# Gated attention and LoRA feed-forward kernel: x1's row statistics move from the second stage to the first, and the load and store queue is reordered

### Which function is being tuned?

```python
def attn(xn, ctx, Wq, Wk, Wv, Wskip):          # xn (16, 256, 2048), ctx (16, 256, 512)
    q = einsum('oc,bcn->bon', Wq, xn); k = einsum('oc,bcm->bom', Wk, ctx); v = einsum('oc,bcm->bom', Wv, ctx)
    attention = softmax(einsum('bcn,bcm->bnm', q, k) / 16, axis=-1)
    return einsum('oc,bcn->bon', Wskip, xn) + einsum('bnm,bcm->bcn', attention, v)

def ffn(xn, A, Bm, W, bias, lw):                # W (2048, 2048), A (8, 16, 2048), Bm (8, 2048, 16)
    h = einsum('bsd,nrd->nbsr', xn, A)
    lora = einsum('nbsr,nor->bso', h, Bm * (2 * lw)[:, None, None])
    return einsum('bsd,od->bso', xn, W) + bias + lora

x1  = x  + tanh(g_xattn) * attn(layernorm(x), ctx, Wq, Wk, Wv, Wskip)
out = x1 + tanh(g_ffn)   * ffn(layernorm(x1), A, Bm, W, bias, lw)     # layernorm over the last axis, 2048
```

### What was edited?

Statistics: every step of the first stage after the first few takes one `bn_stats` of the x1 piece that the step before finished, and `sum_aggregate` closes a batch's statistics at m = 4 of the next batch; only batch 15 is closed in the second stage, after its first quad. `row_stats` is gone, and `prepare` uses the steps k = 3, 4, 5, 7, 8 in both halves. GpSimd forms all sums of a first-half job earlier among its additions. Accumulators: each job's 2 x 2048 columns are loaded and stored as four areas of 1024 columns with a semaphore each, instead of two rows. Queue: `load_xh` is issued one job earlier, W's pair 3 is requested ahead of `turn_x(0)`, and pair 5 is requested block by block as each area of the last first-half job is stored.

```diff
+        def load_w_part(eng, n, blk):
+            p, h, kk = n // 4, n // 2 % 2, n % 2
+            oi, ki = blk // 2, blk % 2
+            o0, d0 = 1024 * oi + CH * h, 1024 * p + CH * ki + 256 * kk
+            eng.dma_start(w_in[:, n % 2, blk, :, :], w[o0:o0 + CH, d0:d0 + 256].rearrange("(t p) d -> p t d", p=P)
+                          ).then_inc(s_wq_in[n % 2], 16)
...
                             load_x(b + 2, q)
                         if m == 3 and b + 2 < B:
...
                             rstd_of(b + 1)
-                        if g == LAG + STEPS + 3:
-                            pool.wait_ge(s_vare2, 1)
-                            nc.gpsimd.tensor_tensor(rstd2[:, 0, :], vare2[:, :], minus_half[:, 0:CT],
+                        if m == 5 and b > 0:
+                            pool.wait_ge(s_vare2, b)
+                            nc.gpsimd.tensor_tensor(rstd2[:, b - 1, :], vare2[:, :], minus_half[:, 0:CT],
...
                                                        in1=x1, op0=ALU.mult, op1=ALU.add).then_inc(s_x1, 1)
                     def sum_stats(n):
-                        q, ct = divmod(n, CT)
+                        b, i = divmod(n, STEPS)
+                        q, ct = divmod(i, CT)
                         dve.wait_ge(s_x1, n + 1)
-                        nc.vector.bn_stats(stats2[:, ct, q, :], xb[:, 0, ct, q * CH:(q + 1) * CH]
+                        nc.vector.bn_stats(stats2[:, ct, q, :], xb[:, b % 3, ct, q * CH:(q + 1) * CH]
                                            ).then_inc(s_stats2, 1)
-                    def sum_aggregate():
-                        dve.wait_ge(s_stats2, STEPS)
+                    def sum_aggregate(b):
+                        dve.wait_ge(s_stats2, STEPS * (b + 1))
+                        if b > 0:
+                            dve.wait_ge(s_rstd2, b)
                         nc.vector.tensor_copy(idle_dve[:, :], minus_half[:, 0:1])
                         for ct in range(CT):
-                            nc.vector.bn_aggr(mv2[:, 0, ct, :], stats2[:, ct, :, :].rearrange("p q s -> p (q s)")
+                            nc.vector.bn_aggr(mv2[:, b, ct, :], stats2[:, ct, :, :].rearrange("p q s -> p (q s)")
                                               ).then_inc(s_aggr2, 1)
-                        dve.wait_ge(s_aggr2, CT)
-                        nc.vector.tensor_scalar(vare2[:, :], mv2[:, 0, :, 1], EPS, 2.0 ** (-2 * U2_EXP),
+                        dve.wait_ge(s_aggr2, CT * (b + 1))
+                        nc.vector.tensor_scalar(vare2[:, :], mv2[:, b, :, 1], EPS, 2.0 ** (-2 * U2_EXP),
                                                 ALU.add, ALU.mult).then_inc(s_vare2, 1)
                     def bt_quarter(k):
...
                             stats_of(n // STEPS, n % STEPS)
+                        if g >= LAG + 2 and g <= NG:
+                            sum_stats(g - LAG - 2)
                         if g < NG:
                             row_sum(g)
...
+                        if m == 4 and 0 < b < B:
+                            sum_aggregate(b - 1)
                         if b == B - 1:
                             if m == 0:
...
                             if m == 6:
                                 dve.wait_ge(s_scanned, SCANS)
                                 nc.vector.tensor_reduce(fmax[:, 2:3], wabs[:, :], AX.X, ALU.max).then_inc(s_fmax, 1)
-                        if LAG < g <= LAG + STEPS:
+                        if g >= NG and g >= LAG + 1:
                             sum_stats(g - LAG - 1)
-                        if g == LAG + STEPS + 1:
-                            sum_aggregate()
                         if g == NG + 1:
                             ffn_scale()
...
             s_xh_in = sem("s_xh_in")
-            s_acc_in = [[sem(f"s_acc_in{i}{r}") for r in range(CT)] for i in range(2)]
-            s_stored = [[sem(f"s_stored{i}{r}") for r in range(CT)] for i in range(2)]
+            s_acc_in = [[sem(f"s_acc_in{i}{r}") for r in range(4)] for i in range(2)]
+            s_stored = [[sem(f"s_stored{i}{r}") for r in range(4)] for i in range(2)]
...
                         sp.dma_start(u32n[:, :, :, :].rearrange("p r i c -> p r (i c)"),
                                      x1_rows[b, :, :, 1024 * p:1024 * (p + 1)]).then_inc(s_xh_in, 16)
-                    def load_acc(job, r):
+                    def load_acc(job, at):
                         p, b = divmod(job, B)
+                        r, oi = at
                         if job >= 2:
-                            sp.wait_ge(s_stored[job % 2][r], 16 * (job // 2))
-                        sp.dma_start(xr[:, job % 2, r, :], (acc_tiles if p else x1_tiles)[b, r, :, :]
-                                     ).then_inc(s_acc_in[job % 2][r], 16)
-
-                    def store(job, r):
+                            sp.wait_ge(s_stored[job % 2][2 * r + oi], 16 * (job // 2))
+                        cols = slice(1024 * oi, 1024 * oi + 1024)
+                        sp.dma_start(xr[:, job % 2, r, cols], (acc_tiles if p else x1_tiles)[b, r, :, cols]
+                                     ).then_inc(s_acc_in[job % 2][2 * r + oi], 16)
+
+                    def store(job, at):
                         p, b = divmod(job, B)
-                        if r == 0:
-                            sp.wait_ge(s_ev, ev_of(job, 5, 1))
+                        r, oi = at
+                        if at in ((1, 1), (1, 0)):
+                            sp.wait_ge(s_add, add_of(job, 4 if oi else 6, 1))
                         else:
-                            sp.wait_ge(s_add, add_of(job, 6, 1))
-                        if p:
+                            sp.wait_ge(s_ev, ev_of(job, 5 if oi else 1, 1))
+                        if p and r == oi:
                             sp.wait_ge(s_bias, 4 * b + 3 + r)
-                        sp.dma_start((out_tiles if p else acc_tiles)[b, r, :, :], xr[:, job % 2, r, :]
-                                     ).then_inc(s_stored[job % 2][r], 16)
+                        cols = slice(1024 * oi, 1024 * oi + 1024)
+                        sp.dma_start((out_tiles if p else acc_tiles)[b, r, :, cols], xr[:, job % 2, r, cols]
+                                     ).then_inc(s_stored[job % 2][2 * r + oi], 16)
...
                         turn(job, slice(6, 7), slice(2, 3), 6, 3)
                         turn(job, slice(4, 6), slice(0, 2), 7, 2)
+                    def load_w_again():
+                        for at in AREAS:
+                            sp.wait_ge(s_stored[1][2 * at[0] + at[1]], 16 * (B // 2))
+                            load_w_part(sp, 5, 2 * at[0] + at[1])
+                        for n in (6, 7):
+                            sp.wait_ge(s_unit, 8 * (n - 1))
+                            load_w_pair(sp, n)
+                        sp.wait_ge(s_unit, 8 * 7)
+                        for at in AREAS:
+                            load_acc(B, at)
+                        sp.wait_ge(s_unit, 8 * 8)
+                        sp.dma_start(biasg[:, :], bias.rearrange("(a n) -> a n", a=1).to_broadcast([P, O])
+                                     ).then_inc(s_bias_in, 16)
+
                     load_xh(0)
-                    sp.wait_ge(s_unit, 8)
-                    load_w_pair(sp, 2)
+                    for n in (2, 3):
+                        sp.wait_ge(s_unit, 8 * (n - 1))
+                        load_w_pair(sp, n)
                     turn_x(0)
-                    sp.wait_ge(s_unit, 16)
-                    load_w_pair(sp, 3)
                     turn_y(0)
                     load_xh(1)
                     sp.wait_ge(s_unit, 24)
-                    for r in range(CT):
-                        load_acc(0, r)
+                    for at in AREAS:
+                        load_acc(0, at)
                     sp.wait_ge(s_unit, 32)
                     load_a_half(sp, 1)
                     for job in range(JOBS):
+                        if job > 0:
+                            store(job - 1, AREAS[3])
                         if job == B:
-                            load_w_pair(sp, 5)
-                            sp.wait_ge(s_unit, 32 + 8)
-                            load_w_pair(sp, 6)
-                            sp.wait_ge(s_unit, 32 + 16)
-                            load_w_pair(sp, 7)
-                            sp.wait_ge(s_unit, 32 + 24)
-                            for r in range(CT):
-                                load_acc(B, r)
-                            sp.wait_ge(s_unit, 32 + 32)
-                            sp.dma_start(biasg[:, :], bias.rearrange("(a n) -> a n", a=1).to_broadcast([P, O])
-                                         ).then_inc(s_bias_in, 16)
-                        if 0 < job < JOBS - 1:
-                            load_xh(job + 1)
+                            load_w_again()
                         if job == B - 1:
-                            for r in range(CT):
```

(84 more changed lines are left out.)

### What does the profiler show before the change?

One profiled execution on the slowest core, in us unless ns is written; L12 is line 12 of the kernel. 1 busy time (PEld: TensorE's weight loads), 2 busy tenths in 40 slices (PEclk: granted clock), 3 DMA queues, 4 the chain that ended last, 5 costly groups with the idle time before them and its releaser, 6 DMA issues.

```text
span 2360.0 us, 28275 instructions
## 1 busy us (share of the span) xinstructions
PE 2216.1 (94%) x10208; PEld 1025.4 (43%) x10208; DVE 1565.8 (66%) x2701; ACT 905.1 (38%) x1589; POOL 966.0 (41%) x715
## 2 busy tenths in 40 slices
PE   4999999999999899979898998988989999999998
PEld 2444444444444444444343443433344444444443
DVE  4887777877777676667566565575566665655753
ACT  3777776777777676451101111011152111111110
POOL 1121211211221111264334344343458876877775
PEclk7999999999999999989999999999999999999999
DMA  4677777877777967454655646546566677677673
GB/s 126 164 180 172 175 182 171 179 180 174 180 176 173 190 149 196 134 165 125 188 169 153 207 122 182 179 133 189 168 200 189 170 212 213 175 207 201 175 224 95
DMA packets 606379, 409.76 MB, mean 174 GB/s; under 512 B 522784, under 2 KB 540192, under 8 KB 589600
## 3 DMA queue, kind: packets, MB, share of 16 engines
q1 hardware_dynamic: 601632, 391.18, 62.6%
q10 hardware_dynamic: 4608, 16.78, 2.6%
HBM read 181.41 MB, written 100.66 MB: 120 GB/s over the span
## 4 chain that ended last, share of the span: by engine, by line
PE 26%; issue 11%; DMA 9%; POOL 6%; DVE 4%; SPq 2%; ACT 1%; POOLq 0%; DVEq 0%; ACTq 0%
DMA xr<-x_scratch 7%; POOL xr L1078 3%; PE ps_a L1362 2%; PE ps_b L1364 2%; PE ps_a L1364 2%; PE ps_b L1362 2%; PE ps_b L1363 2%; PE ps_a L1363 2%; PE ps_c L1364 2%; PE ps_c L1362 2%; PE ps_c L1363 2%; DVE u32n L1264 1%; PE ps_d L1364 1%; PE ps_d L1363 1%; PE ps_d L1362 1%
## 5 line engine op out<-in xcount | busy, mean ns | idle before, releaser
L1078 POOL TENSOR_TENSOR xr<-xr,run 128x512 f32<-128x512 f32 x256 | 346.2, 1366 | 363.7 <-DVE run L1280 328.1
L1179 ACT ACTIVATE un<-u32n 128x512 f16<-128x512 f32 x192 | 115.4, 625 | 831.1 <-DVE u32n L1264 537.9
L358 POOL TENSOR_TENSOR ul<-u,uh 128x512 f16<-128x512 f32 x128 | 155.8, 1221 | 645.6 <-ACT uh L421 535.6
L753 PE MATMUL ps_s<-pt,vh 128*128 128x512 f16 x1024 | 308.6, 383 | 12.4 <-issue 12.4
L1269 DVE TENSOR_TENSOR un<-u32n,un 128x512 f16<-128x512 f32 x192 | 261.5, 1380 | 72.3 <-ACT un L1179 66.6
L440 ACT ACTIVATE pf<-ps_e,nbias,e_scale 128x512 f32<-128x512 f32 x256 | 198.9, 777 | 193.7 <-DVE nbias L584 193.7
L1362 PE MATMUL ps_a<-wc,uc 128*128 128x512 f16 x512 | 205.7, 402 | 65.8 <-DMA uc<-un 65.2
L576 DVE TENSOR_REDUCE nmax<-ps_e 128x1 f32<-128x512 f32 x256 | 175.5, 685 | 87.9 <-PE ps_e L753 87.8
L601 DVE SCALAR_TENSOR_TENSOR pn<-pf,rinv,pn 128x512 f16<-128x512 f32 x256 | 180.9, 748 | 69.6 <-ACT pn L450 68.3
L1363 PE MATMUL ps_a<-wc,uc 128*128 128x512 f16 x512 | 205.0, 400 | 0.0
L1364 PE MATMUL ps_a<-wc,uc 128*128 128x512 f16 x512 | 204.3, 399 | 0.0
(11 more groups left out here) (170 smaller groups left out, 4008.9 us busy)
## 6 DMA issues: line engine op xcount, KB each, us to landing
xb<-in_x SPq DMA_DIRECT2D x64, 512.0 KB, 5.5
x_scratch<-xb SPq DMA_DIRECT2D x64, 512.0 KB, 4.2
u32n<-x_scratch SPq DMA_DIRECT2D x32, 1024.0 KB, 8.8
xr<-x_scratch SPq DMA_DIRECT2D x32, 1024.0 KB, 10.4
acc_scratch<-xr SPq DMA_DIRECT2D x32, 1024.0 KB, 5.7
xr<-acc_scratch SPq DMA_DIRECT2D x32, 1024.0 KB, 10.4
out<-xr SPq DMA_DIRECT2D x32, 1024.0 KB, 5.1
wscan<-in_L_ffn_W ACTq DMA_DIRECT2D x32, 512.0 KB, 4.1
```

The lines of the kernel that those rows point to most:

```text
L358: nc.gpsimd.tensor_tensor(ul[:, ct, cols], u32[:, ct, :], uh[:, ct, cols], ALU.subtract).then_inc(s_ul, 1)
L753: ins = nc.tensor.matmul(dst, lhs, rhs, start=first and n == 0, stop=last and n == len(ops) - 1)
L1078: nc.gpsimd.tensor_tensor(o, o, run[:, h, :], ALU.add).then_inc(s_add, 1)
L1179: nc.scalar.activation(un[:, SLOT[i], 0, :], operand(i), ACT.Copy).then_inc(s_uhi, 1)
```

### How long did it take before?

| what | value |
|---|---|
| time, median of 3 | 2362.38 us (2361.98 to 2363.13) |
| profiled execution | 2361.84 us, span 2360.0 us |
| TensorE matmul busy | 2216.1 us, 94% |
| VectorE, GpSimd, ScalarE busy | 1565.8, 966.0, 905.1 us |
| mean granted TensorE clock | 0.968 of full speed |

### Faster or slower?

Faster: a run takes 5.0% less time than it did.

The changed kernel takes 2243.86 us (median of 4, 2239.37 to 2247.47) against 2362.33 us before: ratio 0.9497, 95% interval 0.9480 to 0.9515, 118.5 us less. The profiled execution, 2247.47 us, is the slowest of the four; its span is 114.3 us shorter than the one before.

A forecast was written before the change was run, and what follows sets the result against it. TensorE was taken to bound the kernel, losing almost wholly in the first half of the jobs. 2362 - 94 (jobs) - 12 (W) - 1 (last store) + 4 (first stage, batch 15) = 2259 us, range 2249 to 2277.

The forecast's parts named there:

- the statistics left the jobs: First half of the jobs: TensorE's 15 waits for transposed operands, 65.2 us, come from VectorE's row wait and statistics before normalising.
- The size of this term: First half of the jobs: at the second half's matmul rate 91 us are lost, about 3 more at both ends; 94 us gained.
- a hunk of the change had no term in the sum: Start of the kernel: the prediction's sum has no term for GpSimd's one-element addition left out for batch 0.
- Mis-sized: the quads of W: W's pairs: two waits of 15.6 us, 12 us of it gained as pairs 3 and 5 go out differently.
- closing batch 15: Among the quads: closing batch 15's statistics there was charged 2 us.
- Mis-sized: the first stage: First stage: one statistic of 680 ns in each 6.5 us step, charged 2 us.
- The idea that lighter steps around the full one take up its overrun: First stage: the fullest step, 6.20 of 6.50 us busy, would be 0.4 us over, with lighter steps around it.
- end, forecast 1: End of the kernel: the shorter last store gives about 1 us.
- The rival that fell: First stage: statistic delays every step, 87 us plus 52 us of clock, about 2394 us; chance of slower 0.02.

### Why was the prediction wrong in size and right in direction?

The kernel went from 2362.33 to 2243.86 us. The forecast was 2259 us, with a range of 2249 to 2277 us.

**Main cause, as forecast: the statistics left the jobs.** The forecast was that TensorE would no longer wait once a job for transposed operands, which came late because VectorE waited for the accumulator rows and took the statistics ahead of normalising. A job of the first half lasted 42.7 us before (from 1080.26 to 1678.28 us, 14 jobs) and 36.3 us after: 94.4 of the 114.3 us between the two traces lie in this half. With the statistics moved and nothing else changed in the second stage it lasted 37.2 us, and that kernel took 2290.5 us, 74 us less than the one before on its chip. Preparing from k = 3 as well took it to 2270.0 us, with no such wait left. So of 6.4 us a job, 5.5 us were due to the statistics and 0.9 us to the late start of the preparation. VectorE waited some 5 us a job for the accumulator rows (62.9 us in 12 jobs), and ran four pairs of statistics of 1.3 us between the evictions; an eviction that stands behind the wait in the program ran only after it. The normalisation began 5.0 us earlier in the job with both gone (26.8 us into it for 31.8). Which of the two, the wait or the statistics' own 5.1 us, made the delay is not shown.

**The size of this term was right.** It was read as 94 us, from the rate of matmuls in the two halves (2445 in 619.7 us, 2497 in 540 us), waits and clock together. The first half shortened by 94.4 us (675.2 to 580.8 us). The waits alone were 65.2 us; a sum of waits would have missed the other 29. Nearly all of these are clock: after 14 of the 15 waits matmuls start 0.43 us apart instead of 0.21, 124 of them in all, which makes 27 us. In the trace of the kernel before, after a wait of 4.52 us the matmuls start 0.43 us apart, twice the 0.215 us of later ones, for six matmuls, and the granted clock of the half was 0.94. These are the levels 1.2 and 2.4 GHz: 512 columns at either make 0.427 and 0.213 us. Behind one wait, of 2.57 us, no matmul was slow.

```profile
1122.90 0.61 PE L1362 MATMUL ps_a<-wc,uc 128*128 128x512 f16 x1 [4.52 <-DMA uc<-un]
1123.30 0.64 PE L1363 MATMUL ps_a<-wc,uc 128*128 128x512 f16 x1
1123.72 0.63 PE L1364 MATMUL ps_a<-wc,uc 128*128 128x512 f16 x1
...
1125.71 0.38 PE L1363 MATMUL ps_a<-wc,uc 128*128 128x512 f16 x1
1125.92 0.38 PE L1364 MATMUL ps_a<-wc,uc 128*128 128x512 f16 x1
```

The Trainium skill says so too in "TensorE: Matmul & The Clock Gate", section "HAM oscillation — how this bites in real kernels": a tile of work that follows a long wait for data starts at the low clock, each time anew. This trace agrees for 14 of its 15 waits (2.6 to 6.2 us); with waits of 0.7 us, in the two kernels with the late preparation and no statistics in the jobs, the granted clock was 1.00 over the same stretch.

**Step that failed: a hunk of the change had no term in the sum.** The change also leaves out, for batch 0, a one-element addition on GpSimd between two partition_all_reduce (in `ctx_max`; the excerpt of the diff under "The change" does not show it). The forecast put this at nothing, without a reason. In the kernel before, GpSimd sat idle 10.06 us ahead of the addition and 5.87 us ahead of the next partition_all_reduce, though each ran for less than 0.4 us, and what follows hung on it: the scales of the weights and of the context, and so TensorE's first product of context and weights. It started at 30.32 us before and at 19.13 us after. Leaving out only this addition took the kernel before to 2353.0 us (ratio 0.9946), and putting it back took the changed kernel to 2256.6 us, 12.7 us more (11.8 us by the ratios to the kernel before). That last time is inside the range, so this term carried the result out of it. It is near the forecast partly by luck: the errors at the quads and in the first stage, below, are of 7.5 and 8 us and cancel. The Trainium skill, in "GPSIMD Engine Reference", section "2.1 Instruction dispatch", states that the first call to a freshly loaded kernel pays "an IRAM-load of approximately 6 µs" that no instruction of the profile shows; the 5.87 us ahead of the partition_all_reduce agree with it in size, and 5.88 us came again ahead of the next one, at batch 1. Of the 10.06 us one was a true wait, as VectorE's input was ready only at 10.30 us; what the other nine are was not tried.

**Mis-sized: the quads of W.** The forecast gained 12 us from the two waits of 15.6 us and charged 2 us for closing batch 15 there, 10 us in all; the two groups of quads shortened by 7.6 and 10.0 us, 17.5 us in all by the unrounded starts. Of the two waits only 2.4 us were left. Beyond that, a wait of 2.57 us of the first quad of the second group for the last evictions went away, and the granted clock rose from 0.86 to 0.93 in the first group and from 0.91 to 0.96 in the second. The clock had been priced for the jobs and not here. W's pair 3 now goes out at 1002.9 us where it stood behind two transposes until 1018.9 us. The forecast gave the gain to the queue alone, but in the second group most of it came with the earlier preparation: with the old queue and the statistics moved the group took 56.6 us with the late and 50.0 us with the early preparation, and that wait for the last evictions was 3.7 us in the first and absent in the second.

**Mis-sized: the first stage.** The charge was 2 us for the statistic of 680 ns a step. With the statistics added there and nothing gained by it, the kernel took 2370.8 us, 5 us (ratio 1.0022) to 7 us (medians) more; the stage was 10.7 us longer in its trace, which is of an execution 2.8 us above the median. The idea that lighter steps around the full one take up its overrun holds between the bursts of loads. What it left out are the places where the stage was already late: the two stalls behind the loads of the LoRA tensors and of W were 6.3 and 4.0 us in the kernel before and 7.6 to 8.2 us and 4.8 to 9.0 us in the kernels with the statistics there (6.9 and 6.7 us without them but with the early start, so not all of that is theirs), and waits of 0.3 to 1.5 us appear at batch boundaries.

**Sum.** In the profiled executions: -11.2 (start), +10.0 (first stage), -7.6 and -10.0 (quads), -94.4 (first half), -1.1 (end, forecast 1) make -114.3 us. The forecast had 0, +2, -10 with the charge for batch 15, -94, -1. The median lies 3.6 us below the profiled execution; the changed kernel's times spread over 8 us. Where that spread arises is open; the second of the two stalls is a candidate, as it alone varied by 4 us between otherwise alike kernels (4.8 to 9.0 us).

**The rival that fell.** That an extra statistic would delay each step of the first stage by its own length (87 us, and 52 us of clock) was priced at 2394 us. It cost 5 to 7 us, with the granted clock of the stage at 0.99 with and without it.

### What carries over to other kernels?

When an engine works in program order, look for its waits on data ahead of work that others hang on: here VectorE spent 5 us a job waiting for rows and 5 us on their statistics, which could have been taken when the rows were made, and that cost TensorE 5.5 us a job with the clock. Price such a boundary by the rate of matmuls against a stretch that has no wait, since the waits alone gave 65 of 94 us. And give each hunk of a diff a term in the sum, the smallest too: a one-element instruction of 0.18 us stood for 11 us, as the engine sat idle ahead of it and ahead of the instruction behind it.

### What did the runs show that was not expected?

- On GpSimd, changing between an ordinary operation and partition_all_reduce shows as idle time with no instruction: 10.06 and 5.87 us at the start of the kernel before, 6.03 and 7.23 us at batch 1 of the changed kernel. Two partition_all_reduce in a row had none of it (0.98 us, a true wait for VectorE; a wait of that kind is in the 10.06 us too).
- A preparation that ends 0.7 us late, 15 times, costs 0.9 us each and leaves the granted clock at 1.00; one that ends some 4 us late costs 6.4 us a job, 2 us of it in clock, at a granted clock of 0.94.
- The kernel took 5 to 7 us more with the statistics in the first stage, where VectorE was busy 727 us of 860 instead of 660, though TensorE never waited for VectorE in that stretch of the kernel before.
